# Attention stages of a two-network graph kernel: where the per-batch scan stands, and how far ahead the expansions run

### What is the reference?

```python
alpha = a_src[src2] + a_dst[dst2] + a_edge
alpha = leaky_relu(alpha, 0.2)
amax = segment_max(alpha, dst2)
ex = exp(alpha - amax[dst2])
den = segment_sum(ex, dst2)
out = segment_sum(xl[src2] * (ex / den[dst2])[..., None], dst2)
```

### Which lines change?

The scan of batch b + 1 no longer stands between the sums of b and the sums of b + 1. It is cut into six pieces (`near_copy`, `scores`, `segment_max`, `carries`, `differences`, `factors`), which VectorE runs ahead of and between the iterations of the sums of batch b; the matching pieces of TensorE and ScalarE stand between groups of theirs. `scores` keeps its wait for the whole gather of its batch, and stands after iteration 1. A `batch(-1)` holds the scan of batch 0. The expansions run two batches ahead (b + 2) where they ran one ahead. The weights `wsw` have two buffers in turn. The loop over the iterations of the sums, a hardware loop before, is unrolled in the program. For the batches 0 and 1 GpSimd waits for expansions (`a_X`) where it had no wait. The core of the diff (the new functions' bodies are the lines of the kernel before, moved):

```diff
+    wsw = [words.rearrange("p (s j) -> p s j", j=2) for words in (w[:, 16 * P:18 * P], k.big[:, at:at + 2 * P])]
...
+        batch(-1, 1, -1)
         batch(0, 0, 0)
...
+    def begins(b):
+        return isinstance(b, int) and b < 0
+
+    def spreads(b):
+        return not isinstance(b, int) or b + 2 < NBATCH
...
                     if s % GROUP == 0:
-                        wait(pool, e_m, (b - 2) * BGROUPS + (s // GROUP + 1))
+                        if isinstance(b, int) and b < 2:
+                            wait(pool, a_X, b * BGROUPS + s // GROUP - 1)
+                        else:
+                            wait(pool, e_m, (b - 2) * BGROUPS + (s // GROUP + 1))
                         pool.sem_inc(s_turn, 1)
...
+            def near_copy(b, link):
+                v.wait_ge(a_X, b * BGROUPS + BGROUPS)
+                link(nc.vector.tensor_copy(near_sb, bank_ad[:, :, 0:2]))
+                link(nc.vector.tensor_tensor(near_sb, near_sb, bank_ad[:, :, 2:4], ALU.add))
+                nc.vector.tensor_tensor(near_sb, near_sb, bank_ad[:, :, 4:6], ALU.add).then_inc(s_near, 1)
+
+            def scores(b, p, turn, link):
...
-                v.wait_ge(a_X, first_group + BGROUPS)
-                link(nc.vector.tensor_copy(near_sb, bank_ad[:, :, 0:2]))
-                link(nc.vector.tensor_tensor(near_sb, near_sb, bank_ad[:, :, 2:4], ALU.add))
-                link(nc.vector.tensor_tensor(near_sb, near_sb, bank_ad[:, :, 4:6], ALU.add))
+                v.wait_ge(s_near, b + 1)
                 for half in range(2):
...
+            def segment_max(b, link):
                 v.wait_ge(s_x3c, b + 1)
                 link(nc.vector.tensor_tensor_scan(fwd, pen[:, 0:P], x3t[:, 1, :], BIG_NEG, ALU.add, ALU.max))
...
+            def carries(b, link):
                 v.wait_ge(s_cr, b + 1)
...
+            def differences(b, link):
+                key = k.keys[:, ds(b * (P + 2), P + 2)]
+                rel = k.dst_rel[:, ds(b * P, P)]
                 v.wait_ge(s_tub, b + 1)
...
+            def factors(b, link):
                 v.wait_ge(s_exp, b + 1)
...
+            def rescale(b):
                 start, = load_offsets(k, v, ACC_ROW, b * P, 1, AW)
                 v.wait_ge(s_fe, 2 * b + 2)
-                v.wait_ge(e_acc, first_group + 1)
+                v.wait_ge(e_acc, b * BGROUPS + 1)
...
-                    ahead = counts(v, first_group + it * UNROLL + BGROUPS, -3, 0)
+                    ahead = counts(v, first_group + it * UNROLL + 2 * BGROUPS, -3, 0)
...
+                        if not begins(b):
+                            stages(u, first, last, (4, begin), (4, lambda c: add(c, 1)), (0, onehot), (4, lambda c: add(c, 2)), (4, lambda c: add(c, 3)))
+                        if spreads(b):
+                            stages(u, first, last, (0, lambda c: turn_onehot(c, (b + 2) * BIT + it, ahead)))
+
+                if not begins(b):
+                    rescale(b)
+                if not ends(b):
+                    near_copy(b + 1, link)
+                if not begins(b):
+                    v.wait_ge(s_done, b + 1)
+                for it in range(BIT + 1):
+                    sums(it, it == 0, it == BIT)
+                    if not ends(b):
+                        if it == 1:
+                            scores(b + 1, 1 - p, turn + p, link)
+                        if it == 3:
+                            segment_max(b + 1, link)
+                        if it == 4:
+                            carries(b + 1, link)
+                        if it == 5:
+                            differences(b + 1, link)
+                        if it == 6:
+                            factors(b + 1, link)
+                assert ends(b) or link.n == LINKS, link.n
...
-                        nc.scalar.activation(k.msg[:, c, :, C:C + 2], wsw[:, ds(s, GROUP), :], ACT.Copy)
+                        nc.scalar.activation(k.msg[:, c, :, C:C + 2], wsw[p][:, s:s + GROUP, :], ACT.Copy)
                         for i in range(GROUP):
-                            last_one = nc.scalar.activation(k.msg[:, c, i, 0:C], flat(gather[:, ds(s + i, 1), 0:C]), ACT.Copy,
-                                                            scale=flat(wsw[:, ds(s + i, 1), 0:1]))
+                            last_one = nc.scalar.activation(k.msg[:, c, i, 0:C], gather[:, s + i, 0:C], ACT.Copy, scale=wsw[p][:, s + i, 0:1])
                         last_one.then_inc(e_m, 1)
+
                     for u in range(UNROLL):
-                        stages(u, first, last, (0, weigh))
-                pipelined(act, BIT, sums)
+                        if not begins(b):
+                            stages(u, first, last, (0, weigh))
+                        if not ends(b):
+                            if (it, u) == (3, 1):
+                                scores_t(b + 1)
+                            if (it, u) == (6, 3):
+                                exponents(b + 1)
+                            if (it, u) == (7, 2):
+                                factor(b + 1)
+
+                if not begins(b):
+                    act.wait_ge(s_wsw, b + 1)
+                for it in range(BIT):
+                    sums(it, it == 0, False)
+                if not ends(b):
+                    weights(b + 1, 1 - p)
...
+                        if not begins(b):
+                            stages(u, first, last, (1, segment_sum))
+                        if spreads(b):
+                            stages(u, first, last, (1, lambda c: expand((b + 2) * BIT + it, (b * BIT + it) * ITER + 2 * P, it * ITER * SLOT, c)))
                         if not ends(b):
-                            stages(u, first, last, (1, lambda c: expand((b + 1) * BIT + it, (b * BIT + it) * ITER + P, column, c)))
-                pipelined(pe, BIT, sums)
+                            if (it, u) == (2, 2):
+                                scores_t(b + 1)
+                            if (it, u) == (4, 1):
+                                ends_t(b + 1)
+                            if (it, u) == (5, 1):
+                                carries_t(b + 1)
+                            if (it, u) == (6, 1):
+                                factor_all(b + 1)
+                            if (it, u) == (7, 2):
+                                weights_t(b + 1)
+
+                if spreads(b):
+                    pe.wait_ge(s_near, b + 2)
+                for it in range(BIT + 1):
+                    sums(it, it == 0, it == BIT)
```

More of the change, by code:

```diff
@@ L927, in gat_edges @@
             "rescaled", "e_onehot", "e_msg", "e_agg", "e_add", "e_acc", "chain", "idx"))
+    s_near = k.sem(n + "near_sb")
     s_gat, gat_base = [k.rows[0:2], k.rows[2:4]], [k.row_base[0:2], k.row_base[2:4]]
@@ L945, in gat_edges @@
     wx = w[:, 14 * P:16 * P].rearrange("p (j e) -> p j e", e=P)
-    wsw = w[:, 16 * P:18 * P].rearrange("p (s j) -> p s j", j=2)
     cols = w[:, 18 * P:18 * P + 4]
@@ L960, in gat_edges @@
     sum_bank = [k.psum[i] for i in (2, 3, 6, 7)]
+    at += UNROLL * GROUP * P // 2
+    wsw = [words.rearrange("p (s j) -> p s j", j=2) for words in (w[:, 16 * P:18 * P], k.big[:, at:at + 2 * P])]
     near = k.pair[:, :, :].rearrange("p u c -> p (u c)")
@@ L963, in gat_edges @@
     near_sb = k.onehot_t[:, 1, 0:2, :].rearrange("p i c -> p (i c)").rearrange("p (s j) -> p s j", j=2)
-    LINKS = 29
+    LINKS = 28
     spread_bf = k.spread_bf[:, :, :].rearrange("p b j -> p (b j)")
@@ L1046, in _ @@
             pipelined(v, BIT, turn_first)
-            def batch(b, p, turn):
-                first_group = b * BGROUPS
+            def near_copy(b, link):
[4 more added lines that the diff above has]
+            def scores(b, p, turn, link):
                 gather = buf[p]
-                link = Chain(v, s_ch, b * LINKS)
                 key = k.keys[:, ds(b * (P + 2), P + 2)]
@@ L1108, in batch @@
                 nc.vector.tensor_scalar(fac, k.iota_col[:, :], k.psum[5][:, 9:10], k.psum[5][:, 8:9], ALU.is_equal, ALU.mult).then_inc(s_fe, 1)
+            def rescale(b):
                 start, = load_offsets(k, v, ACC_ROW, b * P, 1, AW)
                 v.wait_ge(s_fe, 2 * b + 2)
-                v.wait_ge(e_acc, first_group + 1)
+                v.wait_ge(e_acc, b * BGROUPS + 1)
                 to = acc[:, ds(start, C + 1)]
                 nc.vector.tensor_scalar(to, to, fac, None, ALU.mult).then_inc(s_done, 1)
+            def batch(b, p, turn):
+                first_group = b * BGROUPS
+                link = Chain(v, s_ch, (b + 1) * LINKS)
                 def sums(it, first, last):
                     n = counts(v, first_group + it * UNROLL, -4, 1)
-                    ahead = counts(v, first_group + it * UNROLL + BGROUPS, -3, 0)
+                    ahead = counts(v, first_group + it * UNROLL + 2 * BGROUPS, -3, 0)
                     step = (b * BIT + it) * ITER
@@ L1152, in _, with scores_t, exponents, factor @@
             act.preload_act_table_set("natural_log_exp_and_others")
+            def scores_t(b):
```

(27 more changed lines are left out.)

### What does the profiler show before the change?

The page is one execution under the profiler, slowest core; times in us unless marked ns, Lnnn a source line. Parts: engine busy times, 40 slices in busy tenths (PEclk is TensorE's granted clock), DMA queues, the critical chain, the costliest instruction groups (busy, mean ns, idle before and its releaser), DMA issues. The chain is left out here.

```text
span 9470.8 us, 139082 instructions
## 1 busy us (share of the span) xinstructions
PE 5039.0 (53%) x26859; PEld 4231.4 (45%) x26860; DVE 4754.5 (50%) x13904; ACT 3051.2 (32%) x8193; POOL 6518.1 (69%) x6799
## 2 busy tenths in 40 slices
PE   1777776766667777777425253434432434352532
PEld 0555555555555555555325253434432434352532
DVE  6555555555555555555515353444452444353536
ACT  0444444444444444444303131222221222221312
POOL 0677777777577777777457777777716777777770
PEclk6788788888788888887755555555555555555555
DMA  3322232333333222323233232222203222222321
GB/s 107 95 77 75 76 77 76 76 76 76 81 77 77 76 77 76 76 77 76 59 65 62 45 58 48 55 51 52 52 10 61 53 50 56 47 60 44 59 45 28
DMA packets 434828, 606.79 MB, mean 64 GB/s; under 512 B 179990, under 2 KB 217610, under 8 KB 433099
## 3 DMA queue, kind: packets, MB, share of 16 engines
q0 software_dynamic: 214032, 332.71, 17.8%
q1 hardware_dynamic: 215436, 259.05, 10.3%
q10 hardware_dynamic: 5193, 13.44, 0.4%
HBM read 575.04 MB, written 29.63 MB: 64 GB/s over the span
## 5 line engine op out<-in xcount | busy, mean ns | idle before, releaser
L638 POOL DMA_INDIRECT big<-q_table,idx_stage x3328 | 3270.9, 983 | 1007.8 <-issue 932.3
L1016 POOL DMA_INDIRECT big<-xl_table,idx_stage x3328 | 3200.2, 962 | 1008.2 <-issue 984.0
L735 PE MATMUL bank<-big,ident 128*128 128x512 f32 x1664 | 1204.3, 813 | 1275.9 <-DMA big<-q_table,idx_stage 1180.8
L1229 PE MATMUL bank<-msg,onehot 128*128 128x66 f32 x6656 | 1618.6, 427 | 327.9 <-DVE wide L1137 279.4
L1229 PEld LDWEIGHTS bank<-msg,onehot 128*128 128x128 f32 x6656 | 1480.9, 328 | 389.2 <-DVE wide L1137 247.6
L738 PEld LDWEIGHTS bank<-big,wide 128*128 128x128 f32 x6656 | 1195.2, 253 | 566.4 <-issue 566.4
L738 PE MATMUL bank<-big,wide 128*128 x6656 | 1185.2, 338 | 0.0
L538 DVE TENSOR_TENSOR onehot<-iota,dst_rel 128x512 f32<-128x512 f32 x1664 | 1146.0, 689 | 5.1 <-DVE wide L1113 4.9
L1202 PE MATMUL bank<-ident,work 128*128 128x128 f32 x78 | 23.4, 438 | 2038.6 <-DVE work L1079 2038.6
L666 DVE SCALAR_TENSOR_TENSOR work<-bank,work 128x256 f32<-128x256 f32 x832 | 352.2, 423 | 1450.4 <-ACT work L708 1447.2
L703 ACT ACTIVATE work<-bank 128x512 f32<-128x512 f32 x832 | 496.2, 596 | 1772.7 <-PE bank L738 1769.5
(11 more groups left out here) (209 smaller groups left out, 4119.3 us busy)
## 6 DMA issues: line engine op xcount, KB each, us to landing
wide<-rel_rows SPq DMA_DIRECT2D x416, 256.0 KB, 3.4
big<-rel_rows SPq DMA_DIRECT2D x416, 256.0 KB
big<-q_table,idx_stage POOLq DMA_INDIRECT x3328
big<-xl_table,idx_stage POOLq DMA_INDIRECT x3328
big<-in_edge_attr ACTq DMA_DIRECT2D x12, 1024.0 KB, 4.8
q_table<-wide SPq DMA_DIRECT2D x12, 1024.0 KB, 5.2
xl_table<-big SPq DMA_DIRECT2D x12, 520.0 KB, 7.3
edge_rows<-big SPq DMA_DIRECT2D x1, 3341.0 KB, 11.8
```

What stands on the lines that cost most here:

```text
L638: pool.indirect_dma_start(out=ring[:, u, s % GROUP, :], out_offset=None, in_=k.q_table, in_offset=bass.IndirectOffsetOnAxis(ap=k.idx_stage ...
L735: nc.tensor.matmul(k.psum[j][:, :], k.ident[:, :], ring[:, j].rearrange("p i c -> p (i c)"), start=True, stop=False)
L1016: pool.indirect_dma_start(out=buf[p][:, s, :], out_offset=None, in_=k.xl_table, in_offset=bass.IndirectOffsetOnAxis(ap=k.idx_stage[:, s:s ...
L1229: last_one = nc.tensor.matmul(sum_bank[c % UNROLL][:, i * P:i * P + C + 2], k.onehot[:, c % UNROLL, i, :], k.msg[:, c % UNROLL, i, 0:C + 2 ...
```

### How long did it take before?

| | |
|---|---|
| median of three runs | 9464.41 us (9463.39 to 9474.03) |
| profiled execution, its own time | 9472.54 us |
| span of its trace | 9470.8 us |
| busy GpSimd (POOL) | 6518.1 us (69%) |
| busy TensorE (PE) | 5039.0 us (53%) |
| busy VectorE (DVE) | 4754.5 us (50%) |
| busy ScalarE (ACT) | 3051.2 us (32%) |
| granted TensorE clock, mean | 0.651 of full speed |
| first and last gather of the attention layers start at | 4794.6 and 9238.7 us |

### Did it help?

Slower: a run takes 0.87% more time than it did.

The changed kernel takes 9549.92 us (median of 7 runs, 9547.84 to 9559.81), the kernel before 9469.87 us (8 runs beside it, 9463.39 to 9477.06). The ratio is 1.0087, with a 95% interval of 1.0076 to 1.0099: 80 us, 0.87%, slower. The profiled execution has a span of 9538.0 us, where the kernel before had 9470.8; these two single executions differ by 67.2 us.

The account below looks back on a forecast made before the run. GpSimd's gather issue bounds the attention stages; moved groups less the hidden scan add 59 us per layer, 118 in both, less 6 to 10 for unrolling. Forecast 9576 us, 8 times in 10 between 9530 and 9612.

Parts of the forecast that it names:

- hiding the scan in the steady batches: Steady batches of the attention stages: only lengthens VectorE's standstill, 65.7 us on average before each batch's gather lands; no gain expected.
- the new waits of the gathers: GpSimd's gathers: no new wait for weighted messages; the first gathers' wait on expansions may cost a few us at the head.
- 24 groups and 4 lagging groups of additions: Tail of each layer: work of batch 11 moved behind the last gather, 24 x 2.39 = 57 us and 4 x 1.63 = 6.5 us.
- the hidden scan: Tail of each layer: hiding batch 12's scan gives back about 5 us of its 9.8.
- The mis-sized term: Sums: unrolled iterations with constant counts trim some issue time, an estimated 6 to 10 us in all.
- TensorE's floor: Sums: 4 x 0.427 = 1.71 us per group, at which the loss would be about 30 us per layer, 9525 us.
- The strongest way to the other side: Tail: sums of batch 11 run ahead of the wait; hidden scan saves up to 9.8 us per layer, about 9445 us.

### Why was the prediction right?

The main cause of the 80 us: VectorE works in program order, and the scores of batch 12, the last, which wait for the whole of the last gather, stand behind the second of nine passes of the sums of batch 11. (The *scan* of a batch turns its gathered rows into weights and begins with the scores; the *sums* then add the weighted rows up, in 32 groups.) So 24 groups of one-hots and 28 groups of additions of batch 11, which the kernel before did while the last gather was under way, now come after it. That stretch, with the scan's pieces in it, is 63.5 us (6890.10 to 6953.64) in the first attention layer. Against it stand a scan that takes less time of its own and sums of batch 12 that run faster, so that the time behind the last gather's start grew by 46.5 and 44.6 us in the two layers. With only that one batch's scan put back behind the sums, and all the rest of the change kept, the kernel took 9451.4 us where the changed kernel took 9549.9.

Point by point, for what the prediction held:

- It said that the gathers that GpSimd issues bound the attention stages, so that hiding the scan in the steady batches only lengthens VectorE's wait. That held: the wait went from 65.7 to 74.6 us per batch (with the unrolling alone it is 66.6). With the last scan put back, the other twelve scans stay hidden, and the kernel is 18.3 us faster than before; unrolling the iterations alone, with no scan hidden, brought 26.3 us. Hiding the scans adds nothing that can be seen beyond the unrolling, though no run hides them without it.
- It said that the new waits of the gathers cost nothing or a few us. GpSimd waited for expansions 3.7 us in all, 12 times, each 0.3 us long, which is no more than the usual gap between two gathers.
- It counted 24 groups and 4 lagging groups of additions behind the last gather. The timeline shows exactly these. Moving the wait four iterations later left eight groups behind it, and the time fell by 66 us to 9483.9; with VectorE's wait for the last gather taken away it was 9424.6 us.
- It gave the hidden scan 5 us per layer back. The scan took 13.1 us of VectorE's time line in one piece before; the scores and the pieces take 2.7 + 6.7 us in the changed kernel, so 3.7 us came back.

The size was too large: 9576 us was forecast, 112 us above the 9464.4 us known then, and the measured difference is 80 us. The mis-sized term is the unrolling, put at an estimated 6 to 10 us in all, with no row behind it, of which 6 were taken off. The prediction priced the moved groups at 2.39 us, the pace of the kernel before with its hardware loop. Unrolled, with constant counts, they took (56.5 - 6.7) / 24 = 2.08 us, and the sums of the last batch 70.8 us where they took 77.4. So the moved work cost 49.8 + 7.1 = 56.9 us per layer where 63.5 were put down, and the last batch gave back 6.6 us. These two make 13 us per layer, about 26 us in all, 20 more than were taken off. Unrolling alone, in the kernel before, shortened the two tails (the time behind the last gather's start) by 14.6 us for 32 groups each; there are 56 groups to a tail in the changed kernel, for which the same rate gives 25.6 us.

Most of the rest of the gap is the gathers, 10.0 us shorter in the profiled execution, which was not forecast. The kernel with the iterations unrolled alone shows the like (13.0 us). In the traces this goes with fewer gathers that overlap VectorE's one-hot instructions: 1,141 before, 961 in the changed kernel, 849 with the unrolling alone, each of them some 45 ns longer than a gather during which VectorE is idle.

The 9525 us that the prediction named as the time at TensorE's floor rest on a misread row. It took that floor as 4 x 0.427 = 1.71 us per group. The row counts 6,656 matmul instructions, which is eight to a group, and they overlap; its busy time is 1618.6 / 832 = 1.95 us per group. A loss of about 30 us per layer does not follow from 1.71 us either: 24 x 1.71 + 6.5 - 5 is 42.5 us, and with the last batch's 32 groups at that pace as well it is 21. The forecast itself does not use this floor.

The strongest way to the other side, that the sums of batch 11 run ahead of the wait, did not happen: VectorE stood idle for 70.98 us ahead of the scores, with those sums behind them in its program. The kernel that reads the scores of the last batch from rows already there shows what it would have been worth, with the gain of the unrolling in it: 9424.6 us.

### What carries over to other kernels?

Where one engine's stream of transfers bounds a pipeline, as here, expect little from taking work off the other engines in the steady part; ask instead what still has to run after the last transfer. A wait for a whole transfer, moved early into a program that works in order, pushes all that stands behind it past that transfer: here the slack of the steady batches hid this, and the last batch paid in full. So give the last batch its own order. When a change also unrolls a loop, price the moved work at the unrolled pace and not at the pace of the loop.

### What did the runs show that was not expected?

Unrolling the sums with constant counts is worth 0.25 us per group on VectorE in the last batch: the idle time ahead of a group's additions fell from 0.62 us, and from 0.93 once per iteration, to 0.45. Alone it made the kernel 26.3 us faster (0.9972, 0.9961 to 0.9983), which is more than the 14.6 us of the two tails. In the steady batches, which stay inside a loop over batches that holds their counts in registers, a group went only from 2.54 to 2.47 us; that hints at the counts more than at the branch, but other work runs there too, and no run separates the two. There is little more to gain that way: at the unrolled pace TensorE is busy for 46.4 of 50 us in the last sums of the changed kernel (6960 to 7010 us), where it was busy for 40.9 of 50 us in those of the kernel before (6940 to 6990 us).

The time from the first to the last gather lay between 4,207 and 4,220 us over six kernels with the same gathers. In all six traces a gather that overlaps a one-hot instruction of VectorE takes 988 to 993 ns on average, and one during which VectorE is idle 944 to 946 ns. So VectorE's work seems not to be free for the engine that bounds these stages, though no run tests this by itself.
